# Two output rows of a hyperbolic graph-attention layer: GpSimd scales them and adds x, VectorE squares rows 6 and 7 earlier

## The chip, the cores and the metric

The kernel runs on all 8 cores of one Trainium2 chip; each core computes 1024 of the 8192 output rows by itself, with no exchange between cores. The metric is the device time of the slowest core, in microseconds (us). Engine names: TensorE is PE, its weight loads PEld, VectorE is DVE, ScalarE is ACT, GpSimd is POOL, SyncE is SP. SP and ACT issue the stores of the output here.

## The reference, cut to what matters

```python
h = jnp.maximum(_layernorm(x, axis=-1), 0.0)
x = x + _L0_gnn_ref(h, adj, 1, W_gcn, W_att, a_att)
# the end of _L0_gnn_ref, row by row:
h_prime = att @ h                       # masked softmax over the graph, times h
emb = proj(jax.nn.elu(h_prime), c)
s = jax.nn.sigmoid(logmap0(emb, c))     # 256 values per row
# expmap0(s): with n = norm of s[1:]
#   column 0 of the result: built from cosh(n)
#   columns 1 to 255:       sinh(n) * s[1:] / n
```

What concerns the change is the last step. Each node has a sigmoid row `s`. The squares of its columns 1 to 255 are summed, scalars per node follow from that sum (the norm, the two exponentials, cosh and sinh), and the output is `x + factor * s` in columns 1 to 255, with column 0 treated apart.

## The kernel before, in words

A core's 1024 nodes lie as 128 partitions by 8 "rows" (RT = 8; a row here is one node per partition, so 128 x 256 float32, 128 KB). A long first part (loads of `adj` and `x`, masks, matmuls) aggregates the graph. Then come 8 rows of matrix product, ELU and sigmoid, in two batches of four rows (HALF = 4), rows 0 to 3 and rows 4 to 7. Every engine has its own instruction list, written out by hand in the order in which it runs, and engines meet only through semaphores that one engine counts up and another waits for.

The last part, which the change edits:

- ScalarE ends the sigmoids with `sigs` (L625): one instruction for rows 0 to 3, one for rows 4 and 5, one for rows 6 and 7; each counts up `sig_ready`.
- VectorE squares each row and sums it with `sig_square` (L1226).
- ScalarE turns the four sums of a batch into a log, roots and exponentials (L631, L637, L643: `cosh_log`, `cosh_roots`, `cosh_exps`).
- VectorE makes the scalars of a batch with `factors` (L1235 to L1237, three tiny instructions, the later ones waiting for the earlier).
- VectorE writes the output with `finish`: L1244 for column 0 of four rows, then L1247 once per row: `xt = exp_rows * factor + xt`, where `xt` holds x, loaded long before. Each counts up `rows_ready`.
- The stores: SP waits for `rows_ready` and stores rows 0 and 1 (256 KB), rows 2 and 3, rows 4 and 5, row 6 (L374). ScalarE's queue stores row 7 (L692).

Behind this, each engine loads a flag (`wide_flag`) into a register and branches over a long block of instructions that handles inputs for which the fast softmax is not safe; here the branch is taken and the block is skipped. ScalarE does so at L707 and L708, right behind its store. SP waits for all stores at L387. At the end (L100) every engine passes a DRAIN, GpSimd collects them, and the program is over.

GpSimd has no part in these last steps. Its last computing instruction is a MEMSET (L452), after which it loads the flag and branches.

Of the kernel before, what the change touches and what calls it, by code (L numbers as in the profile page):

```python
# [20 lines left out]
ALU = mybir.AluOpType  # L21
# [9 lines left out]
N, D = 8192, 256  # L31
# [4 lines left out]
RT = ROWS // P  # L36
# [4 lines left out]
HALF = 4  # L41
# [57 lines left out]
def gnn_kernel(nc, x_nodes, x_rows, adj_a, w_gcn, weights, out):  # L99
    with ExitStack() as ctx:  # L100
# [3 lines left out]
        def sem(name):  # L104
            return ctx.enter_context(nc.semaphore(name))
# [19 lines left out]
        e8 = sb("e8", [P, 18, RT], F32)  # L125
# [136 lines left out]
        sig_norm_ready = sem("sig_norm_ready")  # L262
        cosh_ready = sem("cosh_ready")
        rows_ready = sem("rows_ready")
        stored = sem("stored")

        fast_done = sem("fast_done")
# [56 lines left out]
        FAST = ((0, RT // 2), (RT // 2, RT))  # L324
        BRT = RT - RT_A

        STORES = ((0, 2), (2, 4), (4, 6)) + tuple((k, k + 1) for k in range(6, RT))

        BATCHES = FAST + tuple((k, k + BRT) for k in range(RT, 2 * RT, BRT))
# [13 lines left out]
        @block.sync  # L343
        def _(sp):
            def load_x(c):

                lows_done(sp, CHUNKS[c][1] - XRING)
                sp.dma_start(h_chunk(c).rearrange("p t d -> p (t d)"), x_chunk(c)).then_inc(x_loaded[c], 16)

            for c in range(len(CHUNKS)):  # L350

                if c in X_AFTER:
                    sp.wait_ge(adj_loaded[X_AFTER[c]], 16)
                if c:
                    load_x(c)
                else:
                    width = HALF * D
                    sp.dma_start(h_chunk(0)[:, 0:HALF, :].rearrange("p t d -> p (t d)"), x_chunk(0)[:, 0:width]).then_inc(x_loaded[0], 16)
                    sp.dma_start(h_chunk(0)[:, HALF:, :].rearrange("p t d -> p (t d)"), x_chunk(0)[:, width:]).then_inc(x_rest_loaded, 16)
                    sp.dma_start(att_all, weights[:, 0:DH * D + D]).then_inc(att_loaded, 16)  # L360
                    sp.dma_start(wgt_all, weights[:, DH * D + D:]).then_inc(weights_loaded, 16)
            sp.wait_ge(adj_loaded[GROUPS - 1], 16)
            lows_done(sp, 5 * RT)
            sp.dma_start(xt, xrow_v).then_inc(xt_loaded, 16)
            sp.wait_ge(flag_ready, 1)
            is_wide = sp.value_load(wide_flag[0:1, 0:1])

            def store(i):
                sp.wait_ge(rows_ready, BATCHES[i][1])
                sp.dma_start(out_v[:, slots_of(i), :], xt[:, slots_of(i), :]).then_inc(stored, 16)  # L370

            for a, b in STORES[:-1]:
                sp.wait_ge(rows_ready, b)
                sp.dma_start(out_v[:, a:b, :], xt[:, a:b, :]).then_inc(stored, 16)  # L374
            with sp.If(is_wide != 0):
                sp.wait_ge(stored, 16 * len(STORES))
                sp.sem_inc(fast_done, 1)
                for c, (a, b) in enumerate(CHUNKS):
                    sp.dma_start(h32[:, a:b, :].rearrange("p t d -> p (t d)"), x_chunk(c)).then_inc(x_again, 16)
                sp.wait_ge(w_cleared, 1)  # L380
                sp.dma_start(w_again[1:P, 0, 0:D - 1], w_gcn[0:P - 1, :]).then_inc(w_loaded, 16)
                sp.dma_start(w_again[:, 1, 0:D - 1], w_gcn[P - 1:D - 1, :]).then_inc(w_loaded, 16)
                sp.dma_start(xt, xrow_v).then_inc(xt_again, 16)
                for i in range(len(FAST), len(BATCHES)):
                    store(i)
                sp.wait_ge(stored, 16 * (len(STORES) + RT // BRT))
            sp.wait_ge(stored, 16 * len(STORES))  # L387

        @block.gpsimd
        def _(pool):  # L390
            pool.memset(ident[:, :], 0.0).then_inc(ident_cleared, 1)
            pool.wait_ge(ident_cleared, 1)
            pool.affine_select(out=ident[:, :], in_=ident[:, :], compare_op=ALU.not_equal, fill=1.0, base=0,
                               pattern=[[-1, P]], channel_multiplier=1).then_inc(ident_set, 1)

            def load_a(q):
                b = (q + 1) * GROUP
                after(pool, used_a, b - RING)
                if b == RING:
                    pool.wait_ge(joined, 2)  # L400
                slots = slice((b - GROUP) % RING, (b - 1) % RING + 1)
                pool.dma_start(ring[:, slots, 0:ROWS], adj_group(q)).then_inc(adj_loaded[q], 16)  # L402

            parting = Chain(pool, part_step)

            def variance(c):

                cs = slice(*CHUNKS[c])
                pool.wait_ge(v_stats, CHUNKS[c][1])
                pool.tensor_tensor(var[:, cs], st[:, cs, 1], st[:, cs, 4], ALU.subtract).then_inc(part_step, 1)  # L410
                parting.n += 1
                parting(pool.tensor_tensor(gr[:, cs], st[:, cs, 2], st[:, cs, 5], ALU.add))
                parting(pool.tensor_tensor(var[:, cs], var[:, cs], var[:, cs], ALU.mult))
                parting(pool.tensor_scalar(gr[:, cs], gr[:, cs], 4.0 / D, 4.0 * LN_EPS, ALU.mult, ALU.add))
                pool.tensor_tensor(var[:, cs], gr[:, cs], var[:, cs], ALU.add).then_inc(var_ready, 1)

            def sum_rest(c):

                cs = slice(*CHUNKS[c])
                pool.wait_ge(h_squared, CHUNKS[c][1])  # L420
                pool.tensor_tensor(hs[:, cs], hs[:, cs], h_chunk(c)[:, :, 0], ALU.subtract).then_inc(time_ready, 1)

            def mean_parts(c):

                cs = slice(*CHUNKS[c])
                a, b = CHUNKS[c]
                slots = slice(a % RING, (b - 1) % RING + 1)
                part = [ring[:, slots, ROWS + i] for i in range(MEANS)]
                pool.wait_ge(inverse_ready, c + 1)
                after(pool, used_a, b - RING)  # L430
                parting(pool.tensor_copy(part[0], inv[:, cs]))  # L431
                parting(pool.tensor_tensor(inv[:, cs], inv[:, cs], part[0], ALU.subtract))
                parting(pool.tensor_copy(part[1], inv[:, cs]))
                pool.tensor_tensor(part[2], inv[:, cs], part[1], ALU.subtract).then_inc(parts_ready, 1)

            pool.wait_ge(x_loaded[0], 16)
            for q in range(0, RING // GROUP - 1):
                load_a(q)
            sum_rest(0)
            for c in range(len(CHUNKS)):  # L440
                mean_parts(c)
                if c + 2 < len(CHUNKS):
                    variance(c + 2)
                if c + 1 < len(CHUNKS):
                    sum_rest(c + 1)
                if c == 0:
                    load_a(RING // GROUP - 1)
                for q in range(RING // GROUP, GROUPS):
                    if c > 1 and CHUNKS[c - 2][0] < (q + 1) * GROUP - RING <= CHUNKS[c - 1][0]:
                        load_a(q)  # L450
            pool.wait_ge(low_ready, 6 * RT)
            pool.memset(spare_flat, 0.0).then_inc(spare_cleared, 1)  # L452

            pool.wait_ge(flag_ready, 1)
            is_wide = pool.value_load(wide_flag[0:1, 0:1])
            with pool.If(is_wide != 0):
                pool.wait_ge(fast_done, 1)
                for j in range(RT // BRT):
                    after(pool, block_free, j)
                    for q in range(GROUPS):  # L460
                        first = (j + 1) * ROWS_B % ROWS
                        src = adj_group(q)[:, :, first:first + ROWS_B]
                        pool.dma_start(adjw[:, q * GROUP:(q + 1) * GROUP, :], src).then_inc(block_loaded, 16)

        @block.scalar
        def _(act):
# [221 lines left out]
            cosh_roots(1)  # L688
            cosh_exps(1)
            a, b = STORES[-1]  # L690
            act.wait_ge(rows_ready, b)
            act.dma_start(out_v[:, a:b, :], xt[:, a:b, :]).then_inc(stored, 16)  # L692

            def work_rows(i):
# [172 lines left out]
        def _(dve):  # L867
# [372 lines left out]
            def finish(i):  # L1240
                ks = slots_of(i)
                if i == 0:
                    dve.wait_ge(xt_loaded, 16)
                own.go(dve.scalar_tensor_tensor(out=xt[:, ks, 0], in0=e8[:, 17, ks], scalar=0.5, in1=xt[:, ks, 0],  # L1244
                                                op0=ALU.mult, op1=ALU.add))
                for k in range(RT)[ks]:
                    dve.scalar_tensor_tensor(out=xt[:, k, 1:D], in0=exp_rows[:, k, 1:D], scalar=e8[:, 16, k:k + 1],  # L1247
                                             in1=xt[:, k, 1:D], op0=ALU.mult, op1=ALU.add).then_inc(rows_ready, 1)

# [46 lines left out]
            rows_of(0, sig_square)  # L1296
            sig_square(HALF)
            sig_square(HALF + 1)
            factors(0)
            sig_square(HALF + 2)  # L1300
            sig_square(HALF + 3)
            finish(0)
            factors(1)
            finish(1)
# [105 lines left out]
```

## Time and profile before

| | us |
|---|---|
| median of 3 runs | 187.5 (187.39 to 187.78) |
| the profiled execution's own time | 188.74 |
| its span on the slowest core (core 1), first to last instruction | 187.2 |
| spans of the 8 cores | 183.4 to 187.2 |
| busy in that span: PE, DVE, ACT, POOL | 137.8, 137.2, 115.2, 33.4 |

The page of the profile shows the busy time of each engine over the whole span. The change touches only its last tenth, so the busy shares say little; the timeline of the last 12 us and the engines' last instructions say more. Times in the timeline count from the span's first instruction. An engine name with a q (ACTq, POOLq) is the engine's sequencer: branches, semaphores, DMA issues.

### The profile page before, as it was taken

What the parts mean: (1) busy time and instruction counts of PE and PEld (TensorE: products, weight loads), DVE (VectorE), ACT (ScalarE), POOL (GpSimd) and SP (SyncE); (2) the same over time, 40 slices, a digit from 0 to 9 for tenths busy, and PEclk for the clock granted to TensorE, in tenths of its full rate; (3) what the DMA queues carried; (4) which work ended last, traced back from release to release, by engine and by line L of the source; (5) the groups of instructions that cost most, each with busy time, mean ns of one, the idle gap of its engine ahead of it and who ended that gap; (6) DMA issues with size and microseconds to landing.
All of it is one profiled execution on the core that took longest, in us unless ns stands there. A gap on an engine that the chain in (4) does not pass through costs nothing.

```text
span 187.2 us, 4139 instructions; the slowest of 8 cores (183.4 to 187.2 us)
## 1 busy us (share of the span) xinstructions
PE 137.8 (74%) x883; PEld 93.1 (50%) x883; DVE 137.2 (73%) x606; ACT 115.2 (62%) x430; POOL 33.4 (18%) x93
## 2 busy tenths in 40 slices
PE   0039209994999999999899879999999989930000
PEld 0028105662566666766566446666666648820000
DVE  0487999969999996997998599698860134674680
ACT  3099689859889788489579569915100023778710
POOL 1391035005002501601331030203100000000000
PEclk9999956999699999999999979999999999995555
DMA  4999999999999999999999999999560000000033
GB/s 113 364 295 183 175 159 174 260 179 170 218 225 168 156 234 184 170 228 219 176 177 264 180 162 166 147 162 168 88 224 4 0 2 2 4 4 0 0 132 99
DMA packets 12205, 28.23 MB, mean 151 GB/s; under 512 B 528, under 2 KB 2576, under 8 KB 11280
## 3 DMA queue, kind: packets, MB, share of 16 engines
q0 software_dynamic: 8448, 16.78, 58.8%
q1 hardware_dynamic: 3584, 11.01, 18.0%
q8 instruction: 9, 0.15, 0.3%
q14 instruction: 20, 0.16, 0.3%
q10 hardware_dynamic: 144, 0.13, 0.2%
HBM read 43.65 MB, written 1.05 MB: 239 GB/s over the span
## 4 chain that ended last, share of the span: by engine, by line
DMA 36%; PE 29%; another core or an unknown queue 17%; DVE 6%; issue 4%; ACT 2%; POOL 2%; DVEq 1%; SPq 0%; ACTq 0%; POOLq 0%
DMA ring<-adj_a 27%; PE psum L775 12%; DMA xs<-x_nodes 9%; PE psum L777 6%; PE psum L776 6%; PE psum L807 3%; POOL ring L402 2%; PE psum L812 2%; DVE st L882 1%; DVE xs L1247 1%; ACT xs L615 1%; PE psum L792 1%; ACT xs L620 1%; DVE xs L1220 0%
## 5 line engine op out<-in xcount | busy, mean ns | idle before, releaser
L775 PE MATMUL psum<-ring,g 128*128 128x512 bf16 x256 | 99.6, 389 | 14.4 <-DVE g L1069 14.4
L777 PE MATMUL psum<-ring,g 128*128 128x259 bf16 x256 | 71.6, 280 | 0.0
L776 PE MATMUL psum<-ring,g 128*128 128x256 bf16 x256 | 71.2, 278 | 0.0
L777 PEld LDWEIGHTS psum<-ring,g 128*128 128x128 f16 x256 | 25.4, 99 | 32.1 <-issue 3.0
L475 ACT ACTIVATE xs<-xs,s 128x256 f32<-128x256 f32 x64 | 31.7, 497 | 12.5 <-DVE s L887 6.3
L775 PEld LDWEIGHTS psum<-ring,g 128*128 128x128 f16 x256 | 25.6, 100 | 18.9 <-issue 15.5
L918 DVE TENSOR_SCALAR ring<-ring,s 128x1024 bf16<-128x1024 bf16 x64 | 31.6, 494 | 1.2 <-DMA ring<-adj_a 1.2
L882 DVE BATCH_NORM_STATS2 st<-xs 128x6 f32<-128x256 f32 x64 | 22.8, 412 | 13.0 <-DMA xs<-x_nodes 12.8
L486 ACT ACTIVATE g<-xs,s 128x256 f16<-128x256 f32 x64 | 28.3, 498 | 4.8 <-DVE s L997 4.8
L1069 DVE SCALAR_TENSOR_TENSOR g<-xs,s,g 128x256 f16<-128x256 f32 x64 | 30.2, 472 | 0.4 <-issue 0.3
L776 PEld LDWEIGHTS psum<-ring,g 128*128 128x128 f16 x256 | 25.4, 99 | 3.8
L481 ACT ACTIVATE junk_a<-xs 128x255 bf16<-128x255 f32 x64 | 25.8, 403 | 0.0
L909 DVE SCALAR_TENSOR_TENSOR junk_v<-xs,v 128x255 bf16<-128x255 f32 x64 | 24.5, 418 | 0.3 <-issue 0.2
L581 ACT ACTIVATE xs<-psum,sc 128x512 f32<-128x512 f32 (+1 forms) x4 | 2.0, 584 | 21.3 <-PE psum L777 21.3
L402 POOL DMA_DIRECT2D ring<-adj_a x16 | 12.4, 776 | 6.1 <-DMA xs<-x_nodes 5.9
L431 POOL CAST ring<-s 128x8 bf16<-128x8 f32 x8 | 2.0, 255 | 63.4 <-DVE s L999 63.4
L481 ACT ACTIVATION_READ_ACCUMULATOR junk_a<-xs 128x1 f32 x64 | 12.1, 189 | 0.0
L475 ACT ACTIVATION_READ_ACCUMULATOR xs<-xs,s 128x1 f32 x64 | 12.0, 188 | 0.0
L733 PE MATMUL psum<-ring 128*128 128x256 f32 x4 | 2.0, 666 | 12.6 <-DVE ring L1017 12.6
L807 PE MATMUL psum<-wj,xs 128*128 128x257 f32 x32 | 8.3, 382 | 0.2 <-issue 0.2
L505 ACT ACTIVATE s<-s 128x8 f32<-128x8 f32 x8 | 1.7, 211 | 10.0 <-DVE s L958 10.0
L733 PEld LDWEIGHTS psum<-ring 128*128 128x128 f32 x4 | 1.2, 323 | 12.7 <-issue 12.6
(146 smaller groups left out, 145.9 us busy)
## 6 DMA issues: line engine op xcount, KB each, us to landing
ring<-adj_a POOLq DMA_DIRECT2D x16, 1024.0 KB, 41.9
xs<-x_nodes SPq DMA_DIRECT2D x7, 1024.0 KB, 10.5
xs<-x_nodes SPq DMA_DIRECT2D x2, 512.0 KB, 6.4
xs<-x_rows SPq DMA_DIRECT2D x1, 1024.0 KB, 5.5
out_rows<-xs SPq DMA_DIRECT2D x3, 256.0 KB, 2.6
ring<-weights SPq DMA_DIRECT2D x1, 384.0 KB, 7.3
ring<-weights SPq DMA_DIRECT2D x1, 256.0 KB, 7.5
out_rows<-xs SPq DMA_DIRECT2D x1, 128.0 KB, 2.3
```

What stands on the lines that cost most here:

```text
L402: pool.dma_start(ring[:, slots, 0:ROWS], adj_group(q)).then_inc(adj_loaded[q], 16)
L475: act.activation(h_tile(t), h_tile(t), ACT.Relu, bias=nsum[:, t:t + 1], scale=2.0, accum_out=hs[:, t:t + 1]).then_inc(h_ready, 1)
L481: act.activation(junk_a[:, t % 2, 1:D], h_tile(t)[:, 1:D], ACT.Square, accum_out=ny2[:, t:t + 1]).then_inc(h_squared, 1)
L486: act.activation(g[:, t, 0, :], h_tile(t), ACT.Copy, scale=gr[:, t:t + 1]).then_inc(high_ready, 1)
L775: pe.matmul(acc_a[h][0], lhs, mask[:, ROWS_B:ROWS_B + BANK], **flags)
L776: pe.matmul(acc_b[h], lhs, mask[:, 0:ROWS_B], **flags)
L777: i = pe.matmul(acc_a[h][1], lhs, mask[:, ROWS_B + BANK:ROWS + MEANS], **flags)
L807: pe.matmul(zp[k % ZBUFS], agg[:, h, rows], wj[:, h, :], start=(h == 0), stop=False)
L882: stats.go(dve.bn_stats(st[:, t, :], h_tile(t)))
L909: dve.scalar_tensor_tensor(out=junk_v[:, t % 2, 1:D], in0=h_tile(t)[:, 1:D], scalar=1.0, in1=v[:, 1:D], op0=ALU.mult, op1=ALU.mult, accum_ ...
L918: dve.tensor_scalar(edges, edges, 0.0, beta[:, t:t + 1], ALU.is_gt, ALU.mult).then_inc(mask_ready, 1)
L1069: dve.scalar_tensor_tensor(out=g[:, t, 1, :], in0=h_tile(t), scalar=gr[:, t:t + 1], in1=g[:, t, 0, :], op0=ALU.mult, op1=ALU.subtract).the ...
```

## The change

GpSimd gets four new instructions behind its MEMSET: two that multiply rows 0 and 1 by their factors in place, two that add x to them. VectorE leaves out L1247 for these two rows. VectorE's squares of rows 6 and 7 move ahead of the first `factors`, which ends with a new count `factors_ready` for GpSimd. SP stores rows 0 and 1 last instead of first, and all counts of `rows_ready` are two lower.

```diff
+        POOL_ROWS = 2
...
-            for a, b in STORES[:-1]:
-                sp.wait_ge(rows_ready, b)
+            for a, b in STORES[1:-1] + STORES[0:1]:
+                if b == POOL_ROWS:
+                    sp.wait_ge(pool_rows_ready, b)
+                    sp.wait_ge(rows_ready, 1)
+                else:
+                    sp.wait_ge(rows_ready, b - POOL_ROWS)
                 sp.dma_start(out_v[:, a:b, :], xt[:, a:b, :]).then_inc(stored, 16)
...
+            pool.wait_ge(factors_ready, 1)
+            for k in range(POOL_ROWS):
+                pool.tensor_scalar(exp_rows[:, k, 1:D], exp_rows[:, k, 1:D], e8[:, 16, k:k + 1], None, ALU.mult)\
+                    .then_inc(row_scaled, 1)
+            pool.wait_ge(xt_loaded, 16)
+            for k in range(POOL_ROWS):
+                pool.wait_ge(row_scaled, k + 1)
+                pool.tensor_tensor(xt[:, k, 1:D], exp_rows[:, k, 1:D], xt[:, k, 1:D], ALU.add).then_inc(pool_rows_ready, 1)
...
             a, b = STORES[-1]
-            act.wait_ge(rows_ready, b)
+            act.wait_ge(rows_ready, b - POOL_ROWS)
             act.dma_start(out_v[:, a:b, :], xt[:, a:b, :]).then_inc(stored, 16)
...
-                for k in range(RT)[ks]:
+                for k in range(RT)[ks] if i else range(POOL_ROWS, HALF):
                     dve.scalar_tensor_tensor(out=xt[:, k, 1:D], in0=exp_rows[:, k, 1:D], scalar=e8[:, 16, k:k + 1],
...
             sig_square(HALF)
             sig_square(HALF + 1)
-            factors(0)
             sig_square(HALF + 2)
             sig_square(HALF + 3)
+            factors(0)
+            dve.sem_inc(factors_ready, 1)
             finish(0)
             factors(1)
             finish(1)
```

VectorE's rows from the squares to the first batch's output, before (`xs` is the buffer that holds `exp_rows`, `elu_rows` and `xt`, `e` the scalars `e8`; the semaphore `v_row` is VectorE's own):

```order
L1226 SCALAR_TENSOR_TENSOR xs,e<-xs 128x255 [waits sig_ready] x6
L1235 TENSOR_TENSOR e<-e 128x4 [waits cosh_ready,sig_norm_ready]
L1236 TENSOR_TENSOR e<-e 128x4
L1237 SCALAR_TENSOR_TENSOR e<-e 128x4 [waits v_row]
L1226 SCALAR_TENSOR_TENSOR xs,e<-xs 128x255 [waits v_row,sig_ready]
L1226 SCALAR_TENSOR_TENSOR xs,e<-xs 128x255 [waits sig_ready]
L1244 SCALAR_TENSOR_TENSOR xs<-e,xs 128x4 [waits xt_loaded]
L1247 SCALAR_TENSOR_TENSOR xs<-xs,e 128x255 x4
```

The same place on VectorE in the changed kernel, where L1226 has become L1244, L1235 to L1237 have become L1253 to L1255, L1244 has become L1262 and L1247 has become L1265:

```order
L1244 SCALAR_TENSOR_TENSOR xs,e<-xs 128x255 [waits sig_ready] x8
L1253 TENSOR_TENSOR e<-e 128x4 [waits cosh_ready,sig_norm_ready]
L1254 TENSOR_TENSOR e<-e 128x4
L1255 SCALAR_TENSOR_TENSOR e<-e 128x4 [waits v_row]
L1262 SCALAR_TENSOR_TENSOR xs<-e,xs 128x4 [waits v_row,xt_loaded]
L1265 SCALAR_TENSOR_TENSOR xs<-xs,e 128x255 x2
```

All eight squares now stand together ahead of the three `factors` rows, and two rows of output are gone; what follows on VectorE (`factors` and `finish` of rows 4 to 7) is as before.

GpSimd's last rows before, from its last small copy to the branch over the skipped block (`s` and `ring` are buffers of the first part):

```order
L433 CAST ring<-s 128x8 [waits part_step]
L434 TENSOR_TENSOR ring<-s,ring 128x8 [waits part_step]
L452 MEMSET xs 128x1536 [waits low_ready]
L455 TENSOR_LOAD wide_flag [waits flag_ready]
L456 COMPARE_AND_BRANCH
```

The same place on GpSimd in the changed kernel, where L433 has become L442, L434 has become L443 and L452 has become L461:

```order
L442 CAST ring<-s 128x8 [waits part_step]
L443 TENSOR_TENSOR ring<-s,ring 128x8 [waits part_step]
L461 MEMSET xs 128x1536 [waits low_ready]
L465 TENSOR_SCALAR xs<-xs,e 128x255 [waits factors_ready]
L465 TENSOR_SCALAR xs<-xs,e 128x255
L470 TENSOR_TENSOR xs<-xs 128x255 [waits xt_loaded,row_scaled]
L470 TENSOR_TENSOR xs<-xs 128x255 [waits row_scaled]
L473 TENSOR_LOAD wide_flag [waits flag_ready]
L474 COMPARE_AND_BRANCH
```

The four new rows come in ahead of GpSimd's flag load and branch, which therefore move from the middle of the program to its last microseconds.

## Rows read from the trace of the kernel before

**Rows 1.** Instructions of L100, core 1: duration ns, then first to last start, us

```profile
L100 POOLq DRAIN  x1: 1410/1410/1410, 152.5 to 152.5; - x1
L100 ACTq DRAIN  x1: 45/45/45, 186.9 to 186.9; - x1
```

**Rows 2.** ScalarE's last store and branch, core 1: timeline, then L708 by itself

```profile
182.12 0.38 ACTq L692 DMA_DIRECT2D out_rows<-xs  x1
...
L708 ACTq COMPARE_BRANCH  x1: 58/58/58, 183.3 to 183.3; - x1
```

**Rows 3.** ScalarE's branch and DRAIN on core 3, then on core 7

```profile
L708 ACTq COMPARE_BRANCH  x1: 58/58/58, 181.9 to 181.9; - x1
...
L100 ACTq DRAIN  x1: 45/45/45, 184.6 to 184.6; - x1
...
L708 ACTq COMPARE_BRANCH  x1: 54/54/54, 180.8 to 180.8; - x1
...
L100 ACTq DRAIN  x1: 45/45/45, 184.7 to 184.7; - x1
```

**Rows 4.** Timeline of VectorE and ScalarE, core 1: start us, length us, instruction

```profile
175.19 0.63 ACT L625 ACTIVATE xs<-xs 128x512 f32<-128x512 f32 x1
175.92 0.43 DVE L1226 SCALAR_TENSOR_TENSOR xs<-xs 128x255 f32<-128x255 f32 x1 [1.42 <-ACT xs L625]
176.22 0.61 ACT L625 ACTIVATE xs<-xs 128x512 f32<-128x512 f32 x1
176.62 0.16 DVE L1235 TENSOR_TENSOR e<-e 128x4 f32<-128x4 f32 x1
177.29 0.42 DVE L1226 SCALAR_TENSOR_TENSOR xs<-xs 128x255 f32<-128x255 f32 x1 [0.17 <-DVE e L1237]
178.06 1.66 DVE L1247 SCALAR_TENSOR_TENSOR xs<-xs,e 128x255 f32<-128x255 f32 x4
178.85 0.30 ACT L643 ACTIVATE e<-e 128x4 f32<-128x4 f32 x2
179.67 0.16 DVE L1235 TENSOR_TENSOR e<-e 128x4 f32<-128x4 f32 x1
180.38 1.66 DVE L1247 SCALAR_TENSOR_TENSOR xs<-xs,e 128x255 f32<-128x255 f32 x4
```

**Rows 5.** Two stretches, core 1: busy by engine, TensorE clock, DMA share, GB/s

```profile
179.67:180.38 0.71, 0.00 (x0) 0.00 (x0) 0.49 (x6) 0.00 (x0) 0.00 (x0) 0.50 0.62 219
182.25:183.75 1.50, 0.00 (x0) 0.00 (x0) 0.00 (x0) 0.00 (x0) 0.00 (x0) 0.50 1.00 326
```

**Rows 6.** SP's last two stores in the timeline, its wait L387, core 1

```profile
181.32 0.88 SPq L374 DMA_DIRECT2D out_rows<-xs  x2
...
L387 SPq EVENT_SEMAPHORE  x1: 17/17/17, 185.1 to 185.1; - x1
```

**Rows 7.** Timeline around 45.6 us, core 1: VectorE and GpSimd

```profile
45.59 0.41 DVE L909 SCALAR_TENSOR_TENSOR junk_v<-xs,v 128x255 bf16<-128x255 f32 x1
45.68 0.39 POOL L421 TENSOR_TENSOR s<-s,xs 128x8 f32<-128x8 f32 x1
```

**Rows 8.** Timeline around the MEMSET, core 1; then all of line L918

```profile
130.31 1.75 DVE L918 TENSOR_SCALAR ring<-ring,s 128x1024 bf16<-128x1024 bf16 x1
130.40 1.38 POOL L452 MEMSET xs<- 128x1536 f32 x1
...
L918 DVE TENSOR_SCALAR ring<-ring,s x64: 425/480/1745, 26.0 to 137.8; 128x1024 bf16<-128x1024 bf16 x64
```

**Rows 9.** GpSimd's small one-input instruction L414, core 1: ns min/median/max

```profile
L414 POOL TENSOR_SCALAR s<-s x6: 193/231/234, 29.3 to 108.9; 128x8 f32<-128x8 f32 x6
```

**Rows 10.** Timeline of core 4, VectorE beside the MEMSET

```profile
130.23 1.37 POOL L452 MEMSET xs<- 128x1536 f32 x1
...
130.64 0.48 DVE L1069 SCALAR_TENSOR_TENSOR g<-xs,s,g 128x256 f16<-128x256 f32 x1
```

**Rows 11.** Timeline of core 7 around 31 us, GpSimd and VectorE

```profile
30.98 0.85 POOL L421 TENSOR_TENSOR s<-s,xs 128x8 f32<-128x8 f32 x1 [1.13 <-ACT junk_a L481]
...
31.29 0.48 DVE L918 TENSOR_SCALAR ring<-ring,s 128x1024 bf16<-128x1024 bf16 x1
```

More of the change, by code:

```diff
@@ L264, in gnn_kernel @@
         rows_ready = sem("rows_ready")
+        factors_ready = sem("factors_ready")
+        row_scaled = sem("row_scaled")
+        pool_rows_ready = sem("pool_rows_ready")
         stored = sem("stored")
@@ L368, in store @@
             def store(i):
-                sp.wait_ge(rows_ready, BATCHES[i][1])
+                sp.wait_ge(rows_ready, BATCHES[i][1] - POOL_ROWS)
                 sp.dma_start(out_v[:, slots_of(i), :], xt[:, slots_of(i), :]).then_inc(stored, 16)
-            for a, b in STORES[:-1]:
-                sp.wait_ge(rows_ready, b)
+            for a, b in STORES[1:-1] + STORES[0:1]:
[4 more added lines that the diff above has]
+                    sp.wait_ge(rows_ready, b - POOL_ROWS)
                 sp.dma_start(out_v[:, a:b, :], xt[:, a:b, :]).then_inc(stored, 16)
```

## The prediction

> **What bounds the kernel now.** Since the change touches only the end, I began with the instructions of the end (L100) and went backwards. The last engine to reach its DRAIN is ScalarE, at 186.9 of a span of 187.2 us; GpSimd reached its own at 152.5 and idled since [rows 1]. ScalarE's end hangs on a chain: its store of row 7 at 182.12, the load of the flag, the branch at 183.3 [rows 2], and then 3.6 us until the DRAIN in which ScalarE runs nothing, because the branch leaves the code at hand. That gap is 2.7 us on core 3 and 3.9 us on core 7 [rows 3], so it has a spread of its own. The stores are not the end: SP's wait for all of them is over at 185.1 [rows 6], 1.8 us before ScalarE's DRAIN. What releases the store of row 7 is VectorE's last output row, which ends at 180.38 + 1.66 = 182.04 [rows 4]. So the kernel ends when VectorE's last row ends, plus 5.2 us (187.2 - 182.04), and the question is what the change does to that row.
>
> **What the move of the squares and the two rows less give.** All from [rows 4]. ScalarE ends the sigmoids of rows 6 and 7 at 176.22 + 0.61 = 176.83. The same handover one instruction earlier took 0.10 us (175.19 + 0.63 = 175.82, VectorE starts at 175.92), so the square of row 6 can start at 176.93. Before, it waited behind the factors until 177.29. Two squares take 0.70 (175.92 to 176.62), so the first factors start at 177.63 instead of 176.62. They take 0.67 (176.62 to 177.29), which brings 178.30; the column 0 instruction takes 0.07 (177.29 to 178.06 less two squares), giving 178.37. Four rows took 179.67 - 178.06 = 1.61, so two take 0.80: the second factors could start at 179.17. Their inputs are there: ScalarE's exponentials end 178.85 + 0.30 = 179.15, which is 1.09 after the last square (178.06), and the last square is now over at about 177.7, so they are ready by 178.8. From the second factors to the rows is 0.71, the four rows take 1.66: VectorE's last row would end at 179.17 + 0.71 + 1.66 = 181.54, that is **0.50 us earlier**. The new count for GpSimd I take at 0.03 (an estimate, between nothing and the 0.10 of a handover): 0.47 earlier. This gain is smaller than the 0.80 of the two rows, since the factors used to fill the wait for the last sigmoids, and now VectorE idles from about 176.7 to 176.93 and does them later.
>
> **What GpSimd's four instructions cost.** They start at about 178.4 and read and write the same SBUF in which VectorE now runs, without a break, instructions that read two SBUF operands each. The trace shows what such neighbours do to each other. An add on GpSimd over 8 elements took 0.39 us beside VectorE's L909: VectorE ended at 46.00, GpSimd at 46.07 [rows 7], so GpSimd waited for the end of the running instruction and then needed only 0.07. The other way round, VectorE's L918, usually 0.48 us, took 1.75 beside a MEMSET of 1.38 that started 0.09 after it was dispatched [rows 8]; it ended 0.28 behind the MEMSET. So one of the two holds something the other needs, for a whole instruction. The Trainium skill has the rule (SBUF — State Buffer, section Who interferes with whom): the two share a pair of SBUF ports as an exclusive lock, and a VectorE instruction with two SBUF inputs contends with a GpSimd instruction that reads SBUF, whichever issues second being blocked in full; the trace agrees for L909, which has two such inputs, with the 46.07 behind 46.00 above; for L918, which has one, the same section names another cause, a two-port mode, and the 1.75 agrees with that. No run here yet shows VectorE's L1247 beside a long GpSimd read.
>
> How long is each hold? The trace has no GpSimd arithmetic over 255 elements. The MEMSET writes 1536 in 1.38 [rows 8]; the fixed part of a small instruction is 0.19 [rows 9]; (1.38 - 0.19) / 1528 is 0.78 ns per element, or 0.20 us for 255 elements of one stream. A scaling has a read and a write stream: 0.20 if they overlap, 0.40 if not; I take 0.30. An add has two reads and a write: 0.20 to 0.60; I take 0.50, near the top, on the guess that an engine that can't read beside one of VectorE's instructions [rows 7] hardly has two read streams at once. The fixed part I leave out, since [rows 7] shows only 0.07 of the work behind the wait. Sum: 2 x 0.30 + 2 x 0.50 = **1.60 us** in which VectorE is held, bounds 0.80 and 2.00. The Trainium skill (GPSIMD Engine Reference, section 3.1) gives 4.497 us for an add over 2048 float32, an estimate of 0.56 for 255; with that the sum would be 1.72.
>
> What of it costs nothing? Only where VectorE has nothing to run: within the second factors it is busy 0.49 of 0.71 [rows 5], so 0.22. Everything else (rows 2 and 3, column 0, the factors, rows 4 to 7) is in line behind the port. Net: -0.47 + 1.60 - 0.22 = **+0.91 us** on VectorE's last row; with the low holds +0.11, with the high ones and nothing hidden +1.53.
>
> **What moves behind it.** ScalarE's store, flag load and branch follow the last row as before, so their ends shift by the same 0.91. The gap behind the branch I leave at core 1's 3.6; its bounds are the 2.7 and 3.9 of other cores [rows 3]. The stores bunch: SP's rows 4 and 5, row 6 and row 7 were 512 KB in the final burst, now rows 0 and 1 join them, 256 KB more at 326 GB/s [rows 5], 0.80 us. SP's wait would end at 185.1 + 0.9 + 0.8 = 186.8, still 1.0 before ScalarE's DRAIN at 187.8: hidden, and if ScalarE's gap shrank to 2.7 it would just show. GpSimd's own tail is hidden too: its adds end near 181.6, and even with a DRAIN of 1.41 [rows 1] behind flag load and branch it is done about 184.
>
> **The sum.** The profiled execution took 188.74, of which 187.2 is the span and 1.5 lies around it; it runs 1.2 over the median. I apply the difference to the median: 187.5 + 0.9 = **188.4 us**.
>
> **The rivals.** First, VectorE isn't held at all: GpSimd waits for its turns and works in the gaps, and the 0.47 stays: 187.0, faster. For it speaks that VectorE's L1069, with two SBUF inputs, took its usual 0.48 in the middle of a MEMSET on core 4 [rows 10]; against it, that a MEMSET reads nothing, and the new instructions do. It decides if GpSimd's holds that reach VectorE sum to less than 0.47. Chance 0.15. The Trainium skill's rule above is the opposite of this rival.
>
> Second, VectorE keeps the port for several instructions in a row: on core 7 GpSimd's L421 took 0.85, from 30.98 to 31.83, past the whole of L918, which started only at 31.29 [rows 11]. Then GpSimd gets in once or twice, say a scaling of 0.30 and part of an add, about 0.5 in all, and its other work comes after VectorE's last row: two adds of 0.7 behind 182.0 end at 183.4, the store of rows 0 and 1 lands 3.0 later (as row 7's did, 182.12 to 185.1 [rows 2, 6]), at 186.4, before ScalarE's 186.9. Time unchanged, 187.5, within 0.2. Chance 0.20.
>
> Third, more than held: GpSimd's holds at 2.00 and beyond, or the late store becoming the end once the adds finish after 184.8 (3.0 before 187.8), each us later costing one. 189.3 or more. Chance 0.05.
>
> **How the numbers follow.** The forecast has 0.60, with a range of its own of 187.6 (+0.11) to 189.0 (+1.53), shifted at most a few tenths by ScalarE's gap. The range that leaves out the first and the third rival is 187.4 to 189.2. What can be told from no change is about 0.2%, 0.38 us. The first rival gives faster 0.15, and 0.01 comes from a short gap in the others. Same has the second rival less a little, and the low end of the forecast: 0.20. Slower 0.64.
>
> **What the profile after would show.** Right: L1265 rows of 0.7 to 1.0 us beside GpSimd's instructions instead of 0.48; first factors at about 177.6 on core 1's scale; last row some 0.9 later against the last sigmoid (176.83 + 5.2 before, 6.1 after); ScalarE still last at its DRAIN. Wrong: L1265 at 0.48 throughout means the first rival; GpSimd's adds over 1 us each and ending behind VectorE's last row mean the second. The prediction also fails if SP's final wait ends after ScalarE's DRAIN, or if ScalarE's gap moves by more than 0.5 on all cores.

## The result and the profile after

The changed kernel takes 189.18 us in the median of 5 runs (188.8 to 189.51), the kernel before 187.78 in 5 runs (187.39 to 188.26): a ratio of **1.0064**, 95% interval 1.0037 to 1.009. By the ratio it is slower by 1.2 us (the two medians are 1.4 apart); 0.9 had been forecast. The absolute forecast, 188.4, was worked out from a median of 187.5 and is 0.8 too low: 189.18 lies just inside the upper end of the range, 189.2.

The profiled execution does not show this in its span, which is 187.2 as before on its slowest core. Cores reach the end at different times (the spans were 183.4 to 187.2, mean 185.0; now 185.3 to 187.2, mean 186.4), so I compare the end alone, counted from the end of ScalarE's last sigmoid (L625, now L643). "The last row" below always means the end of VectorE's last output row, counted from there. From there VectorE's last row took 5.21 us on every core before [rows 4] and takes 6.16 or 6.17 on every core now: +0.95, where +0.91 was forecast. The end of the program is 10.05 after the last sigmoid in the mean of the cores before and 10.99 now. A second measure takes in every run and not the profiled one alone, the mean span of all eight cores over all runs: 186.34 now, against 185.26 (31 runs) and 185.14 (14 runs) of the kernel before, measured beside the experiments.

Timeline of VectorE, GpSimd and ScalarE in the changed kernel, core 4 (start us, length us, instruction), each instruction in the stretch where it stands alone:

```profile
175.13 0.61 ACT L643 ACTIVATE xs<-xs 128x512 f32<-128x512 f32 x1
175.85 0.42 DVE L1244 SCALAR_TENSOR_TENSOR xs<-xs 128x255 f32<-128x255 f32 x1 [0.23 <-ACT xs L643]
176.54 0.16 DVE L1253 TENSOR_TENSOR e<-e 128x4 f32<-128x4 f32 x1
177.33 0.97 POOL L465 TENSOR_SCALAR xs<-xs,e 128x255 f32<-128x255 f32 x1 [44.52 <-DVEq L1320]
177.39 0.71 DVE L1265 SCALAR_TENSOR_TENSOR xs<-xs,e 128x255 f32<-128x255 f32 x1
178.01 0.47 DVE L1265 SCALAR_TENSOR_TENSOR xs<-xs,e 128x255 f32<-128x255 f32 x1
178.29 0.99 POOL L465 TENSOR_SCALAR xs<-xs,e 128x255 f32<-128x255 f32 x1
178.41 0.15 DVE L1253 TENSOR_TENSOR e<-e 128x4 f32<-128x4 f32 x1
178.48 0.36 DVE L1254 TENSOR_TENSOR e<-e 128x4 f32<-128x4 f32 x1
179.26 0.72 POOL L470 TENSOR_TENSOR xs<-xs 128x255 f32<-128x255 f32 x1
179.31 0.95 DVE L1265 SCALAR_TENSOR_TENSOR xs<-xs,e 128x255 f32<-128x255 f32 x1
179.94 0.90 POOL L470 TENSOR_TENSOR xs<-xs 128x255 f32<-128x255 f32 x1
180.18 1.33 DVE L1265 SCALAR_TENSOR_TENSOR xs<-xs,e 128x255 f32<-128x255 f32 x2
181.04 0.87 DVE L1265 SCALAR_TENSOR_TENSOR xs<-xs,e 128x255 f32<-128x255 f32 x2
```

Read it in pairs. Each of GpSimd's four instructions lengthens exactly one VectorE instruction, which starts at most 0.24 us behind it; the extra time is called the hold: the first scaling an output row from 0.47 to 0.71, the second the tiny L1254 from 0.16 to 0.36, the adds two rows from 0.47 to 0.95 and to 0.94 (the pair at 180.18, 1.33 long with 0.39 for its second row). The four holds are 0.23, 0.20, 0.48 and 0.46, **1.37 us**. All other rows keep their 0.47. The square of row 6 starts 0.11 after the sigmoids end (175.85, 175.74), the first factors 0.80 after.

The last instructions, core 4: ScalarE's branch (the line that was L708), the DRAINs, SP's wait for the stores (was L387):

```profile
L726 ACTq COMPARE_BRANCH  x1: 58/58/58, 183.2 to 183.2; - x1
...
L100 POOLq DRAIN  x1: 1524/1524/1524, 180.7 to 180.7; - x1
L100 ACTq DRAIN  x1: 80/80/80, 186.9 to 186.9; - x1
...
L396 SPq EVENT_SEMAPHORE  x1: 17/17/17, 185.3 to 185.3; - x1
```

ScalarE is still the last to drain. Its gap, from the branch to the DRAIN, is 3.6 here and 3.24 in the mean of the eight cores; before, that mean was 3.18 ([rows 2, 3] show three of the cores). SP's wait is over 1.6 before ScalarE's DRAIN here and 0.5 to 1.6 on the eight cores, 0.97 in the mean, so the bunched stores stay hidden.

### The profile page after: what moved, and what is told of

It is laid out like the page before. It is cut to its first block, busy times and chain, and to the rows that moved or that the text cites. A ratio compares the mean times of both kernels' runs of the same rounds, so it can differ in the third digit from the quotient of the medians.

```text
span 187.2 us, 4147 instructions; the slowest of 8 cores (185.3 to 187.2 us)
## 1 busy us (share of the span) xinstructions
PE 136.1 (73%) x883; PEld 92.6 (49%) x883; DVE 137.0 (73%) x604; ACT 114.7 (61%) x430; POOL 37.0 (20%) x97
## 4 chain that ended last, share of the span: by engine, by line
DMA 36%; PE 28%; another core or an unknown queue 17%; DVE 6%; issue 4%; ACT 3%; POOL 2%; SPq 0%; DVEq 0%; ACTq 0%; POOLq 0%
DMA ring<-adj_a 27%; PE psum L793 11%; DMA xs<-x_nodes 9%; PE psum L795 6%; PE psum L794 6%; PE psum L825 3%; POOL ring L411 2%; PE psum L830 2%; DVE st L900 1%; DVE xs L1265 1%; ACT xs L633 1%; PE psum L810 1%; ACT xs L638 1%; DVE xs L1238 0%
## 5 line engine op out<-in xcount | busy, mean ns | idle before, releaser
L793 PE MATMUL psum<-ring,g 128*128 128x512 bf16 x256 | 98.0, 383 | 14.2 <-DVE g L1087 14.2
L795 PE MATMUL psum<-ring,g 128*128 128x259 bf16 x256 | 70.7, 276 | 0.0
L794 PE MATMUL psum<-ring,g 128*128 128x256 bf16 x256 | 70.4, 275 | 0.0
L795 PEld LDWEIGHTS psum<-ring,g 128*128 128x128 f16 x256 | 25.1, 98 | 31.1 <-issue 1.4
L793 PEld LDWEIGHTS psum<-ring,g 128*128 128x128 f16 x256 | 25.2, 99 | 18.7 <-issue 15.6
L936 DVE TENSOR_SCALAR ring<-ring,s 128x1024 bf16<-128x1024 bf16 x64 | 30.9, 482 | 2.9 <-DMA ring<-adj_a 2.9
L794 PEld LDWEIGHTS psum<-ring,g 128*128 128x128 f16 x256 | 25.0, 98 | 3.4
L465 POOL TENSOR_SCALAR xs<-xs,e 128x255 f32<-128x255 f32 x2 | 2.0, 983 | 44.5 <-DVEq L1320 44.5
```

The lines of the kernel that those rows point to most:

```text
L793: pe.matmul(acc_a[h][0], lhs, mask[:, ROWS_B:ROWS_B + BANK], **flags)
L794: pe.matmul(acc_b[h], lhs, mask[:, 0:ROWS_B], **flags)
L795: i = pe.matmul(acc_a[h][1], lhs, mask[:, ROWS_B + BANK:ROWS + MEANS], **flags)
L936: dve.tensor_scalar(edges, edges, 0.0, beta[:, t:t + 1], ALU.is_gt, ALU.mult).then_inc(mask_ready, 1)
```

## The experiments

The theory: a GpSimd instruction that reads SBUF holds VectorE's next instruction. The rivals: the move of the squares or the bunched stores cost the time, or any GpSimd work does.

**Rows 0 and 1 left out.** VectorE and the stores as in the changed kernel, GpSimd only counts.

```diff
-            for k in range(POOL_ROWS):
-                pool.tensor_scalar(...).then_inc(row_scaled, 1)
             pool.wait_ge(xt_loaded, 16)
             for k in range(POOL_ROWS):
-                pool.wait_ge(row_scaled, k + 1)
-                pool.tensor_tensor(...).then_inc(pool_rows_ready, 1)
+                pool.sem_inc(pool_rows_ready, 1)
```

> The changed kernel with GpSimd's four instructions taken out; rows 0 and 1 of the output are neither scaled nor given x. Port theory (each GpSimd instruction that reads SBUF holds one VectorE instruction, 0.2 us for a scaling and 0.47 for an add): every output row on VectorE takes 0.47, the last one ends 4.8 us after the last sigmoid instead of 6.2 in the changed kernel and 5.2 before; time about 0.4 us under the kernel before, ratio 0.998. Rival (the loss comes from the stores that bunch at the end or from the later factors): ratio stays near 1.006.

Ratio 0.999 (0.9959 to 1.0021). The rows on VectorE, core 5:

```profile
L1261 DVE SCALAR_TENSOR_TENSOR xs<-xs,e x6: 478/478/479, 178.6 to 181.3; 128x255 f32<-128x255 f32 x6
```

All six take 0.478, and the last row ends 4.81 or 4.82 after the last sigmoid on each core. So GpSimd's four instructions cost VectorE 6.17 - 4.81 = 1.36, the sum of the four holds to within 0.01. Of the 0.40 that VectorE gains on the kernel before, the end keeps 0.14 in the mean (9.91 for 10.05), because ScalarE's gap is 3.44 here and was 3.18 before; the time can't be told from the kernel before. The stores and the place of the squares are those of the changed kernel, so neither of them makes the 1.0064.

**Only the squares moved.**

```diff
-            factors(0)
             sig_square(HALF + 2)
             sig_square(HALF + 3)
+            factors(0)
             finish(0)
```

> The kernel before with only the squares of rows 6 and 7 moved ahead of the first factors; VectorE still writes all eight rows, stores as before. The sum of the prediction gives 0.3 us later for VectorE's last row (0.8 for two rows less 0.5): last row 5.5 us after the last sigmoid, ratio 1.0016. Port theory says nothing more is lost here. Rival (the later factors cost the time): most of the 1.2 us is here, ratio 1.005 or more.

Last row 5.49 after the last sigmoid, as expected; ratio 1.0011 (0.9981 to 1.004). The move by itself costs VectorE 0.28.

**GpSimd only writes.** MEMSETs in place of the scalings and the adds.

```diff
-                pool.tensor_scalar(exp_rows[:, k, 1:D], exp_rows[:, k, 1:D], e8[:, 16, k:k + 1], None, ALU.mult)\
+                pool.memset(exp_rows[:, k, 1:D], 0.0).then_inc(row_scaled, 1)
...
-                pool.tensor_tensor(xt[:, k, 1:D], exp_rows[:, k, 1:D], xt[:, k, 1:D], ALU.add).then_inc(pool_rows_ready, 1)
+                pool.memset(xt[:, k, 1:D], 0.0).then_inc(pool_rows_ready, 1)
```

> The changed kernel with GpSimd's two scalings and two adds replaced by MEMSETs over the same 255 elements of the same rows, so rows 0 and 1 come out as zeros. Port theory with reads as the cause: a GpSimd instruction that only writes doesn't hold VectorE's rows, each takes 0.47, last row 4.8 us after the last sigmoid, ratio 0.998. Rival (any GpSimd instruction on SBUF holds VectorE): four holds of about 0.2, last row 5.6 after the last sigmoid, ratio 1.002.

Rows on VectorE and MEMSETs on GpSimd, core 3:

```profile
L1264 DVE SCALAR_TENSOR_TENSOR xs<-xs,e x6: 476/477/478, 178.2 to 180.9; 128x255 f32<-128x255 f32 x6
...
L465 POOL MEMSET xs<- x2: 310/310/310, 178.1 to 178.4; 128x255 f32 x2
```

The MEMSETs run beside the rows from 178.2 on and hold none of them: last row 4.82, ratio 0.9991 (0.9962 to 1.0019). For these rows it is GpSimd's reading that holds VectorE, not its writing; the one-input L918 is another case, since a MEMSET did hold it [rows 8]. The rule of the Trainium skill (SBUF — State Buffer, Who interferes with whom) has it so for a VectorE instruction with two SBUF inputs, and this run agrees: 0.477 beside writes, 0.71 to 0.95 beside reads.

**GpSimd after VectorE's last row.**

```diff
             pool.wait_ge(factors_ready, 1)
+            pool.wait_ge(rows_ready, RT - POOL_ROWS)
```

> The changed kernel in which GpSimd waits for VectorE's last row before its four instructions, so the two never run beside each other; the output is complete. Port theory: VectorE's rows 0.47 each, last row 4.8 us after the last sigmoid; GpSimd alone takes some 0.4 for a scaling and 0.7 for an add, 2.2 in all, and the store of rows 0 and 1 goes out about 2.4 after the last row and lands 2.5 to 3.0 later, about when ScalarE reaches its DRAIN (5.2 after the last row): ratio 0.998 to 1.002. Rival (GpSimd's instructions are 1 us each by themselves, not by waiting): the store comes 4 us after the last row and is the end, ratio 1.008.

GpSimd's instructions with nothing beside them, and the DRAINs of ScalarE and SP, core 5:

```profile
L466 POOL TENSOR_SCALAR xs<-xs,e x2: 923/934/946, 182.5 to 183.5; 128x255 f32<-128x255 f32 x2
...
L471 POOL TENSOR_TENSOR xs<-xs x2: 710/710/710, 184.4 to 185.0; 128x255 f32<-128x255 f32 x2
...
L100 ACTq DRAIN  x1: 45/45/45, 186.3 to 186.3; - x1
L100 SPq DRAIN  x1: 7/7/7, 188.9 to 188.9; - x1
```

VectorE is free (last row 4.81), but the ratio is 1.009 (1.0057 to 1.0123): now the store of rows 0 and 1 is the end, and SP drains 2.6 after ScalarE here, 2.0 in the mean of the cores. My 2.2 us for the four instructions was wrong (they take 3.2) and the rival's figure half right: an add is 0.71 by itself, a scaling 0.93.

**Scaling by a constant**, to see why a scaling is that long. The rows below are core 1's.

```diff
-                pool.tensor_scalar(exp_rows[:, k, 1:D], exp_rows[:, k, 1:D], e8[:, 16, k:k + 1], None, ALU.mult)\
+                pool.tensor_scalar(exp_rows[:, k, 1:D], exp_rows[:, k, 1:D], 0.5, None, ALU.mult)\
```

> The changed kernel in which GpSimd scales rows 0 and 1 by the constant 0.5 instead of each node's factor, so these rows come out wrong. It tells what makes a scaling 0.93 us long on GpSimd while it holds VectorE for only 0.2. If the length comes from the per-node factor (read per partition), a scaling falls to about 0.4 (the fixed 0.19 and 0.20 for 255 elements) and the hold stays at 0.2, because both versions read one operand of 255 elements; VectorE's last row stays 6.0 to 6.2 us after the last sigmoid. Rival (hold grows with the instruction's length): the hold falls by half too, last row about 5.9.

```profile
L465 POOL TENSOR_SCALAR xs<-xs x2: 905/917/929, 179.5 to 180.3; 128x255 f32<-128x255 f32 x2
```

It stays 0.92 us long: not the per-node factor. What makes it long is open, and since the length did not fall, the run does not test whether the hold follows it. This kernel ran once (190.31 us), so only its profile is used. The last row ends 6.21 after the last sigmoid. The adds meet other neighbours here, the tiny L1262 and then a row:

```profile
181.25 1.39 POOL L470 TENSOR_TENSOR xs<-xs 128x255 f32<-128x255 f32 x2
181.29 0.70 DVE L1262 SCALAR_TENSOR_TENSOR xs<-e,xs 128x4 f32<-128x4 f32 x1
```

L1262, four elements per partition and usually 0.17, becomes 0.70.

**Two more adds.**

```diff
+            for k in range(POOL_ROWS):
+                pool.tensor_tensor(spare[:, 6 + k, 1:D], exp_rows[:, k, 1:D], exp_rows[:, k, 1:D], ALU.add)
```

> The changed kernel with two more adds on GpSimd behind the four, over the same rows into a buffer that is no longer used; the output is complete. Port theory: each further add holds one more output row on VectorE by 0.47 (rows 6 and 7 take 0.94 instead of 0.47), last row 7.1 us after the last sigmoid instead of 6.2, ratio to before about 1.011. Rival (the rows are slow for another reason, such as the factors or the stores): last row stays at 6.2, ratio 1.006.

Timeline of the last row and the last add, core 4:

```profile
183.36 0.79 POOL L472 TENSOR_TENSOR xs<-xs 128x255 f32<-128x255 f32 x1
183.60 0.82 DVE L1267 SCALAR_TENSOR_TENSOR xs<-xs,e 128x255 f32<-128x255 f32 x1
```

The last row ends 6.87 after the last sigmoid: 0.35 for each further add, not 0.47 (these took their two operands from one row and wrote a third place). More GpSimd reads hold VectorE longer, at a smaller price each. The time of the slowest core did not show it: 1.0069 (1.0042 to 1.0096), not apart from the changed kernel's 1.0064. ScalarE's gap was 2.68 in the mean, 0.56 shorter than in the changed kernel, so most of the 0.70 came back there; the mean span of all cores over all runs rose by 0.5, to 186.85.

**The squares back in their old place, GpSimd's rows kept.**

```diff
-            sig_square(HALF + 2)
-            sig_square(HALF + 3)
             factors(0)
             dve.sem_inc(factors_ready, 1)
+            sig_square(HALF + 2)
+            sig_square(HALF + 3)
```

> The changed kernel with the squares of rows 6 and 7 back behind the first factors, GpSimd starting from there; everything else of the change stays. Port theory: VectorE saves 0.8 for two rows and loses four holds, 0.22 + 0.22 + 0.47 + 0.47 = 1.38, wherever they fall while VectorE is busy: last row 5.8 us after the last sigmoid instead of 5.2 before and 6.2 with the move, ratio 1.003. Rival (the move is what makes GpSimd and VectorE collide): last row 5.2 or less, ratio 1.000 or below.

Both expectations missed: last row 6.15, ratio 1.011 (1.0059 to 1.0161; two of its six runs stand at least 1.7 us above the others, and the interval takes in 1.0064). The rows are all free (0.47), the holds fell on tiny instructions. Timeline, core 4, in two parts:

```profile
177.54 0.42 DVE L1244 SCALAR_TENSOR_TENSOR xs<-xs 128x255 f32<-128x255 f32 x1 [0.26 <-DVE e L1255]
177.56 1.48 POOL L465 TENSOR_SCALAR xs<-xs,e 128x255 f32<-128x255 f32 x1 [43.81 <-DVEq L1318]
177.89 0.42 DVE L1244 SCALAR_TENSOR_TENSOR xs<-xs 128x255 f32<-128x255 f32 x1
178.24 0.35 DVE L1262 SCALAR_TENSOR_TENSOR xs<-e,xs 128x4 f32<-128x4 f32 x1
...
179.57 0.17 DVE L1253 TENSOR_TENSOR e<-e 128x4 f32<-128x4 f32 x1 [0.20 <-ACT e L661]
179.96 0.16 DVE L1254 TENSOR_TENSOR e<-e 128x4 f32<-128x4 f32 x1 [0.22 <-issue]
180.15 1.40 POOL L470 TENSOR_TENSOR xs<-xs 128x255 f32<-128x255 f32 x2
180.24 0.65 DVE L1255 SCALAR_TENSOR_TENSOR e<-e 128x4 f32<-128x4 f32 x1
181.00 0.57 DVE L1262 SCALAR_TENSOR_TENSOR xs<-e,xs 128x4 f32<-128x4 f32 x1
181.49 1.66 DVE L1265 SCALAR_TENSOR_TENSOR xs<-xs,e 128x255 f32<-128x255 f32 x4
```

An add costs 0.4 to 0.5 there as well (0.65 and 0.57 for the usual 0.16 and 0.17), the first scaling 0.19 (0.35 for 0.16). On top VectorE waits 0.20 for ScalarE ahead of the second factors, which I had left out, and 0.22 ahead of L1254, for which the profile names no cause; that this is the second scaling's hold is not shown. The first scaling shows the other side too: it starts with the square of row 6, both squares keep their 0.42, and the scaling takes 1.48 instead of 0.93. Here VectorE held GpSimd, past two instructions.

**Row 7 stored by SP**, in the kernel before and in the changed one: this asks whether ScalarE's store, flag load and branch are the end. The edit is the one to the kernel before; in the changed kernel `STORES[1:-1]` becomes `STORES[1:]`, so that SP stores row 7 ahead of rows 0 and 1.

```diff
-            for a, b in STORES[:-1]:
+            for a, b in STORES:
...
-            act.wait_ge(rows_ready, b)
-            act.dma_start(out_v[:, a:b, :], xt[:, a:b, :]).then_inc(stored, 16)
```

> The kernel before with the store of row 7 moved from ScalarE's queue to the end of SP's. If ScalarE's store, flag load and branch are what ends the kernel, ScalarE now branches before VectorE's last rows, its DRAIN comes about 6.4 us after the last sigmoid instead of 9.8, and the end passes to SP (store landing at about 8.5, or its own branch gap of some 3.0 behind a branch at 5.8): 0.8 to 1.4 us faster, ratio 0.993 to 0.996. Rival (the stores' landing is the end, as a reader of the DMA rows alone would say): no gain, ratio 1.000 to 1.002.

> The changed kernel with the store of row 7 moved to SP, ahead of rows 0 and 1. ScalarE leaves the path; the last of four SP stores goes out about 0.4 later than in the changed kernel and lands about 10.1 us after the last sigmoid: about 0.6 faster than the changed kernel, still 0.4 to 0.8 slower than before, ratio to before 1.002 to 1.004, and slower than row 7 on SP in the kernel before by the 1 us that GpSimd's work costs VectorE plus the longer burst. Rival: as in the other run, no gain, 1.006.

In the kernel before: ratio **0.9936** (0.9912 to 0.996), the fastest kernel here and 1.2 us under the kernel before. The DRAINs, core 2:

```profile
L100 ACTq DRAIN  x1: 80/80/80, 183.0 to 183.0; - x1
L100 DVEq DRAIN  x1: 59/59/59, 184.8 to 184.8; - x1
L100 SPq DRAIN  x1: 7/7/7, 185.7 to 185.7; - x1
```

ScalarE is now first of these three, SP with the stores' landing last. In the changed kernel the same edit gave 1.0064 (1.0038 to 1.0089), no better than the changed kernel's own, where 1.002 to 1.004 was expected. Its end is 10.47 after the last sigmoid, 0.5 less than 10.99, but on the profiled slowest core the sigmoids themselves ended 1.8 to 3.8 us later than on the others. The mean span of all cores over all runs is 186.04, 0.3 less than the changed kernel's, so part of the gain is there; why the slowest core does not show it is open.

## Why the prediction was right, point by point

- **What bounds the end: right.** It is ScalarE's chain behind VectorE's last row. Taking ScalarE's store away gave 1.2 us; taking GpSimd's work away brought VectorE's row forward by 1.36.
- **The gain of 0.47 on VectorE: slightly too large.** Without the holds the last row ends 4.81 after the last sigmoid instead of 5.21: 0.40. The start of the square at +0.10 and the loss by the move (0.28 measured for 0.3) were right; the count for GpSimd cost 0.09 where I gave it 0.03 (from the start of the last instruction of the first factors to that of the column 0 instruction it is 0.43, and 0.34 in the run that moves the squares without the count).
- **The holds: right in kind, each too large.** 0.30 was taken for a scaling and 0.23 and 0.20 were measured; 0.50 for an add, 0.48 and 0.46 measured. The sum is 1.37 for 1.60. The bounds took write streams in; the writes hold none of these rows, as the MEMSETs showed, and one read stream at the 0.20 of [rows 8, 9] per operand comes within 0.08 of all four.
- **The 0.22 hidden in the second factors: wrong.** Nothing was hidden. Net was 1.37 for the forecast 1.38, so two misses of the sum cancelled, and +0.95 came out for +0.91. That it came so close is luck.
- **The whole-instruction hold: wrong.** The prediction has the one engine held for all of the other's instruction. The Trainium skill says so too (SBUF — State Buffer, SBUF: two separate sides): whichever of the two starts first has the shared pair of ports for its whole instruction. The measurement decides otherwise for GpSimd's reads. A scaling is 0.97 us long and held VectorE for 0.23; the next row, with two SBUF inputs, ran its plain 0.47 from 178.01, while that scaling was still going until 178.30 and the second one behind it. With the lengths that GpSimd's instructions have alone, 0.93 and 0.71, whole-instruction holds would sum to 3.3 us; the prediction's 1.60 was near because it estimated these lengths at 0.30 and 0.50.
- **ScalarE's gap and SP's stores: right in the mean.** The gap's means are 3.24 and 3.18, but on single cores it moved by up to 0.95 either way; SP is 0.97 ahead in the mean and 0.5 at the least, 1.0 forecast.
- **The rivals.** VectorE not held at all: refuted by 0.71 and 0.95. VectorE keeping the port: not in the changed kernel, where each GpSimd instruction got in behind at most the running row and one tiny instruction, but with the squares in their old place a scaling waited past two squares. The store of rows 0 and 1 as the end: not in the changed kernel, only where GpSimd waits for VectorE's last row and where SP stores row 7 as well.

The forecast difference of 0.9 lies in the measured interval of 0.7 to 1.7 us (0.0037 to 0.009 of 187.8).

## What to carry to other kernels

Moving an output row from VectorE to GpSimd only pays if GpSimd holds VectorE for less than VectorE saves: here a row cost 0.20 to 0.23 for the scaling and 0.46 to 0.48 for the add and saved 0.40. Count GpSimd's reads as a price on VectorE's two-input instructions even where GpSimd itself has free time. And check which engine's last branch ends the program before shortening the computation ahead of it: one store on another queue gave as much as this change lost.

## What the runs showed of the hardware that was not expected

- GpSimd's multiply of 128x255 float32 by a factor per node takes 0.93 us alone, its add of two operands 0.71, a MEMSET beside VectorE's rows 0.31: the multiply, with one such operand, is the longest, also with a constant (0.92, beside VectorE's rows).
- The hold follows what GpSimd reads, not how long it runs: 0.15 to 0.23 for one operand, 0.40 to 0.54 for two, whatever VectorE has next, 255 elements or 4 (an L1262 of 0.17 becomes 0.70 in the run with the constant scaling); 0.35 where both operands were the same row.
- ScalarE's gap behind its branch has means from 2.62 (row 7 on SP, changed kernel) to 3.44 (rows 0 and 1 left out) and swallowed 0.3 to 0.4 us of what VectorE gained or lost in two runs. Stores in flight alone do not set it: in the kernel before, core 0 has 3.74 and core 4 has 2.66, with SP's wait over 8.41 after the last sigmoid on both. What fills it can be seen in the DMA queues, here between 183.4 and 186.8, the gap of core 1 in the kernel before (packets, MB, share of the 16 engines):

```profile
q14 instruction: 2, 0.02, 2.0%
```

These are two packets of 8 KB of instructions. On each core of all the runs one such packet ends inside the gap, 1.1 to 1.4 us before ScalarE's DRAIN; it takes 0.31 to 1.92 us and starts 0.9 to 2.4 us behind the branch. So the gap goes with the loading of code, as the prediction had it; what makes a packet late or long is open.
